# Two stacked attention layers on one core: the attention output turned by VectorE in 32x32 blocks, and a different split of the row maxima in late steps

## The chip, the cores and the metric

The kernel runs on one core of a Trainium2 chip. The time is that of one execution on the device, in microseconds. Before the change three runs gave 238.85, 239.07 and 240.08 us, median 239.07.

The core's engines work side by side and each takes its instructions in order: TensorE (PE, matmuls and transposes), VectorE (DVE), ScalarE (ACT), GpSimd (POOL) and the sync engine (SP, here only for DMA). They wait for each other on semaphores that the kernel sets by hand.

## What is computed

The input x is 16 sequences of 128 tokens with 128 features, in float32. Layer 0, with 16 heads of 8 features, a mask, a gate on a second input (context), and a feed-forward part of width 512:

```
t   = layer_norm(x) * g1 + be1
q, k, v = t @ Wq.T + bq, t @ Wk.T + bk, t @ Wv.T + bv        # 16 heads
p   = softmax(q k^T / sqrt(8) + (1 - mask) * -1e9)
x2  = x + (p v) @ Wo.T + bo + ctx @ Wg.T + bg
x3  = x2 + relu((layer_norm(x2) * g2 + be2) @ W1.T + b1) @ W2.T + b2
```

Layer 1 takes its queries from x3 and its keys and values from the context:

```
q, k, v = x3 @ Wq1.T + bq1, ctx @ Wk1.T + bk1, ctx @ Wv1.T + bv1
y   = layer_norm(softmax(q k^T / sqrt(8)) v @ Wo1.T + bo1 + x3) * gamma + beta
```

## The kernel before

**Steps.** A batch n is one sequence in one layer: n = 0 to 15 is layer 0, n = 16 to 31 layer 1. Two batches make a group G = n // 2; G = 0 to 15. The order of all work is written out by hand, for each engine, in `early_step(n)` for n up to 20 and `late_step(n)` for n = 21 (`LATE`) to 31 (`LAST`), and then a tail. `divmod(n, 2)` gives m and odd; work for whole groups hangs on m and on whether n is odd.

**One batch's attention.** The 16 heads are four units r of four heads each. `scores(n)` makes four matmuls with 32 rows each, one per unit, into the PSUM banks S0 to S3. DVE's `scores_max(n, r)` takes one head at a time (four instructions a unit): it adds the mask (layer 0), copies the scores to `t_sb` and keeps the row maximum in `mx`. GpSimd's `subtract(n, r)` subtracts the maximum for a whole unit (128x512). TensorE's `turn(n, r)` transposes the unit with four transposes into a PSUM bank, and ScalarE's `exps(n, r)` writes the exponentials to `p_sb`. In early steps units 0, 2 and 3 are turned into bank E and unit 1 into bank S0, so each turn into E waits for the exponentials of the last one. `turn(n, 2)` and `turn(n, 3)` are issued in step n+1. `values(n)` sums exponentials times values (32 matmuls, 32 columns each) into bank O, transposed: it lies with head features on the partitions, and one extra column per head carries the sum of the exponentials. In early steps it is the last of step n+1, in late steps it is in the middle of step n+2.

**The output's way.** Before, bank O goes through five instructions on three engines: ScalarE's `o_out` copies it to `oT` (L562), TensorE's `o_turn` transposes both halves (L279), DVE's `normalise` inverts the sums (L751) and multiplies (L753) to `o_n`, `o_back` transposes back (L284), and ScalarE's `a_out` copies to `aT` and adds the values' bias (L569). `attn_out(G)` (L421, L422, L424) multiplies `aT` by the output weights, and for layer 0 adds the gate's matmul.

**Work around it.** For the layer norms: `stats_of_x`, `sum_x2`, `stats_of_x2`, `norm_shift` on DVE, `rstd_of_a`, `rstd_of_b`, `biased_x`, `biased_x2`, `biased_x3` and `mask_bias` on GpSimd. `v_project(m)` (L358 or L361) makes the values of group m+1 and, in layer 0's rear part, also turns x3 (L365); ScalarE's `v_out(m)` copies both out of bank D0 (L642, L646). `hidden_a`, `hidden_b`, `ff` are the feed-forward part; `qk` the projections to keys and queries; the sync engine's `place_k` copies the keys into block form.

ScalarE's early step is: `o_out(n-2)`, `exps(n-1, 2)`, then `v_out(m)` if n is odd or `xn_out` if even, `exps(n-1, 3)`, then the first half of the hidden layer or `norm_b`, `a_out(n-2)`, `exps(n, 0)`, `exps(n, 1)` and the rest.

Of the kernel before, what the change touches and what calls it, by code (L numbers as in the profile page):

```python
# [22 lines left out]

NT, OW, VW = NH // 2, HD + 1, 32
# [9 lines left out]
def build(nc, x, ctxT, mask, w, vecs, rows, out):  # L34
    with ExitStack() as es:
# [10 lines left out]
        s_ident, s_zero, s_ones, s_og = sem("ident_made"), sem("kbd_zeroed"), sem("v_aug_set"), sem("bias_og_made")  # L46
# [21 lines left out]
        s_sub_last, s_OP_last, s_x2_last = sem("last_unit_subtracted"), sem("last_attn_out_ready"), sem("last_x2_made")  # L68
# [9 lines left out]
        bias_og = sb("bias_og", [128, 128])  # L78
        expo = sb("expo", [128, 2])
# [59 lines left out]

        def turn_bank(n, r):  # L140
# [11 lines left out]
        out_bank = lambda n: S_ps[n - (LAST - 1)] if n >= LAST - 1 else O_ps  # L152

# [61 lines left out]
        def _(pe):  # L215
            mm, transpose = nc.tensor.matmul, nc.tensor.transpose

            def scores(n):
# [9 lines left out]
                if n > 0:  # L228
                    pe.wait_ge(s_max, UN * n)
                    if not late(n - 1):  # L230
                        pe.wait_ge(s_exp, UN * (n - 1) + 2)
                for r in range(UN):
                    tile = slice(32 * r, 32 * r + 32)
                    mm(S_ps[r][:].rearrange("p (h k) -> p h k", h=UH), q_sb[tile, par, half(b)], kbd[tile, par, :, half(b)],  # L234
                       start=True, stop=True).then_inc(s_S, 1)

            def values(n, halves=(0, 1)):
# [6 lines left out]
                if 0 < n < LAST - 1:  # L244
                    pe.wait_ge(s_aT, n)
# [30 lines left out]
            def o_turn(n):  # L276
                pe.wait_ge(s_oT, n + 1)
                for c in range(2):
                    last = transpose(out_bank(n)[:, half(c)], oT[:, half(c)], ident[:])  # L279
                last.then_inc(s_oturn, 1)  # L280

            def o_back(n):
                pe.wait_ge(s_on, n + 1)
                transpose(out_bank(n)[:, half(0)], o_n[:, :, :].rearrange("p h d -> p (h d)"), ident[:]).then_inc(s_oback, 1)  # L284

            def turn_xn(G):

                pe.wait_ge(s_xn, G + 1)
                if G >= 3:
                    pe.wait_ge(s_x2, G - 2)  # L290
# [4 lines left out]
            def turn_xn2(G):  # L295
# [5 lines left out]
                if NORM_IN_D0 <= G < NG - 4:  # L301
                    pe.wait_ge(s_x2, G + 2)
                    if any_group(G + 5):
                        pe.wait_ge(s_q, G + 5)
                elif G >= NG - 4:
                    pe.wait_ge(s_aT, LAST - 1)
                    pe.wait_ge(s_y, G - NG0)
# [4 lines left out]
            def turn_last(b):  # L312

                pe.wait_ge(s_xn_last, b + 1)
                transpose((E_ps, D_ps[1])[b][:, half(0)], xn[:, half(b)], ident[:]).then_inc(s_R2_last, 1)

            def qk(G):
# [17 lines left out]
                if G - 4 >= SUM_IN_D0:  # L335
                    pe.wait_ge(s_x2, G - 3)
# [57 lines left out]

            def attn_out(G):
                bank = sum_bank(G)
                if G >= SUM_IN_D0:

                    if G < NG - 2:
                        if any_group(G + 3):  # L400
                            pe.wait_ge(s_vaug, G + 4)
                        pe.wait_ge(s_x2, G)
                        if G - 2 >= NORM_IN_D0:
                            pe.wait_ge(s_y, G - 2 - NG0 + 1)
                    else:
                        pe.wait_ge(s_max, UN * N - 1)

# [674 lines left out]
```

## Time and profile before

| | |
|---|---|
| median of 3 runs | 239.07 us |
| the profiled execution | 239.35 us |
| its span, first to last instruction | 237.6 us |
| TensorE busy | 222.9 us, 2424 matmuls |
| GpSimd busy | 181.7 us |
| VectorE busy | 161.2 us |
| ScalarE busy | 154.3 us |
| mean granted TensorE clock | 0.989 |

In the profile a line is named L and its number, a transfer or tile by the program's name. Timeline rows give start, length, engine, line, operation, output and input, and in brackets the idle time before it and what ended that. A row of the table by stretch gives the stretch and its length, then the busy time and number of instructions of PE, its weight loads (PEld), DVE, ACT and POOL, the granted TensorE clock as a share of 2.4 GHz, the DMA share and GB/s. Starts and ends of matmuls overlap, since they are pipelined. The waits and the chain are inferred from semaphores.

### The profile page before, as it was taken

How to read it: one execution, taken by the hardware profiler on the slowest of the kernel's cores; microseconds unless marked ns; L12 is line 12 of the kernel's file. 1: busy time of each engine (PE TensorE's matmuls, PEld its weight loads, DVE VectorE, ACT ScalarE, POOL GpSimd, SP SyncE). 2: the span in 40 equal slices, each digit the busy share in tenths (PEclk: the TensorE clock that was granted, in tenths of full speed). 3: DMA queues.
4: the chain of work that ended last, by engine and by line, in shares of the span. 5: the costliest groups of instructions: out<-in, count | busy, mean ns of one | idle time of the engine just before them, and what ended most of it. 6: DMA issues, size and time to landing. Idle time of an engine off the chain costs nothing.

```text
span 237.6 us, 7483 instructions
## 1 busy us (share of the span) xinstructions
PE 222.9 (94%) x2424; PEld 174.0 (73%) x2424; DVE 161.2 (68%) x1260; ACT 154.3 (65%) x349; POOL 181.7 (76%) x233
## 2 busy tenths in 40 slices
PE   7978888999999999999999999999999999999862
PEld 7765565779887797878878788787677767776741
DVE  3276777667776687656766567667778887879572
ACT  2456656678767777677674776756666767767633
POOL 3779988968888888778876578576877978688851
PEclk9999999999999999999999999999999999999995
DMA  6502910000000000000000000000000101010002
GB/s 187 201 0 65 318 40 6 26 0 4 22 3 22 4 3 23 1 24 3 0 26 0 19 6 7 22 3 23 4 22 4 47 6 44 11 36 1 25 25 66
DMA packets 7670, 8.03 MB, mean 34 GB/s; under 512 B 1616, under 2 KB 6992, under 8 KB 7632
## 3 DMA queue, kind: packets, MB, share of 16 engines
q1 hardware_dynamic: 7344, 7.28, 9.3%
q8 instruction: 20, 0.33, 0.6%
q10 hardware_dynamic: 288, 0.27, 0.3%
q14 instruction: 18, 0.15, 0.2%
HBM read 4.53 MB, written 1.05 MB: 24 GB/s over the span
## 4 chain that ended last, share of the span: by engine, by line
PE 88%; DVE 4%; ACT 2%; issue 2%; POOL 2%; POOLq 0%; ACTq 0%; DVEq 0%
PE E L273 16%; PE S L234 14%; PE O L251 13%; PE D L391 6%; PE D L273 4%; PE S L273 4%; PE D L343 3%; PE O L439 3%; PE D L383 3%; PE D L374 3%; PE O L279 3%; PE D L344 3%; PE O L284 2%; DVE t_sb L740 2%; PE D L422 2%
## 5 line engine op out<-in xcount | busy, mean ns | idle before, releaser
L928 POOL TENSOR_TENSOR t_sb<-t_sb,mx 128x512 f32<-128x512 f32 x127 | 130.1, 1042 | 30.6 <-DVE t_sb L742 16.8
L556 ACT ACTIVATE p_sb<-E 128x512 f32<-128x512 f32 x85 | 50.8, 598 | 40.9 <-PE E L273 39.6
L740 DVE CUSTOM_DVE_ANT_0 t_sb<-S,mb 128x128 f32<-128x128 f32 x256 | 57.1, 285 | 25.4 <-PE S L234 25.4
L742 DVE TENSOR_SCALAR_CACHE_REDUCE t_sb<-S 128x128 f32<-128x128 f32 x256 | 56.1, 286 | 17.2 <-PE S L234 17.2
L273 PE MATMUL E<-ident,t_sb 128*128 128x128 f32 x340 | 52.7, 278 | 2.8 <-ACT p_sb L556 2.5
L273 PEld LDWEIGHTS E<-ident,t_sb 128*128 128x128 f32 x340 | 37.4, 141 | 21.8 <-issue 14.1
L234 PE MATMUL S<-kbd,q_sb 32*128 32x512 f32 x256 | 36.5, 639 | 0.0
L251 PE MATMUL O<-p_sb,v_aug 128*32 128x128 f32 x960 | 32.4, 276 | 0.0
L251 PEld LDWEIGHTS O<-p_sb,v_aug 128*32 128x32 f32 x960 | 24.4, 109 | 4.8 <-issue 3.3
L742 DVE DVE_READ_ACCUMULATOR t_sb<-S 128x1 f32 x256 | 21.2, 83 | 0.0
L740 DVE DVE_READ_ACCUMULATOR2_ANT mx<- 128x1 f32 x256 | 21.2, 83 | 0.0
L562 ACT ACTIVATE oT<-O 128x256 f32<-128x256 f32 x30 | 11.5, 384 | 8.9 <-PE O L251 8.9
L391 PE MATMUL D<-wT,hT 128*128 128x128 f32 x128 | 16.9, 275 | 0.0
L569 ACT ACTIVATE aT<-O,vec 128x128 f32<-128x128 f32 x30 | 10.9, 364 | 7.2 <-PE O L284 7.1
L391 PEld LDWEIGHTS D<-wT,hT 128*128 128x128 f32 x128 | 15.6, 192 | 0.0
L651 ACT ACTIVATE hT<-D,vec 128x256 f32<-128x256 f32 x32 | 13.7, 489 | 2.2 <-PE D L374 2.2
L234 PEld LDWEIGHTS S<-kbd,q_sb 32*128 32x128 f32 x256 | 10.0, 182 | 5.9 <-issue 5.4
L273 PE MATMUL D<-ident,t_sb 128*128 128x128 f32 x88 | 13.3, 274 | 0.0
L556 ACT ACTIVATE p_sb<-D 128x512 f32<-128x512 f32 x22 | 13.1, 596 | 0.0
L556 ACT ACTIVATE p_sb<-S 128x512 f32<-128x512 f32 x21 | 12.7, 604 | 0.0
L273 PE MATMUL S<-ident,t_sb 128*128 128x128 f32 x84 | 12.6, 273 | 0.0
L279 PE MATMUL O<-ident,oT 128*128 128x128 f32 x60 | 11.7, 276 | 0.8 <-ACT oT L562 0.8
(127 smaller groups left out, 366.0 us busy)
## 6 DMA issues: line engine op xcount, KB each, us to landing
kbd<-k_sb SPq DMA_DIRECT2D x60, 32.0 KB, 1.8
x_all<-in_x SPq DMA_DIRECT2D x8, 128.0 KB, 4.3
m_all<-in_mask SPq DMA_DIRECT2D x8, 128.0 KB, 4.4
cT<-in_ctxT SPq DMA_DIRECT2D x2, 512.0 KB, 5.5
out_dram<-y_out SPq DMA_DIRECT2D x7, 128.0 KB, 1.9
wT<-in_w SPq DMA_DIRECT2D x1, 640.0 KB, 5.6
rep<-in_rows ACTq DMA_DIRECT2D x1, 256.0 KB, 4.0
wT<-in_w SPq DMA_DIRECT2D x1, 256.0 KB, 3.0
```

What stands on the lines that cost most here:

```text
L234: mm(S_ps[r][:].rearrange("p (h k) -> p h k", h=UH), q_sb[tile, par, half(b)], kbd[tile, par, :, half(b)], start=True, stop=True).then_inc ...
L251: last = mm(out_bank(n)[VW * j:VW * (j + 1), half(xx)], pair[:, VW * y:VW * (y + 1)], p_sb[:, (UN * n + r) % RP, half(i)], start=(y == 0), ...
L273: last = transpose(turn_bank(n, r)[:, half(i)], t_sb[:, u % RT, i], ident[:])
L279: last = transpose(out_bank(n)[:, half(c)], oT[:, half(c)], ident[:])
L391: last = mm(D_ps[0][:, half(b)], hT[:, j, half(b)], W(W_2 + j), start=(j == 0), stop=(j == NJ - 1))
L556: A(p_sb[:, u % RP], turn_bank(n, r)[:], ACT.Exp).then_inc(s_exp, 1)
L562: A(oT[:], out_bank(n)[:, 0:NT * VW], ACT.Copy).then_inc(s_oT, 1)
L569: A(aT[:, G % 2, b], out_bank(n)[:, half(0)], ACT.Identity, bias=col(BV if first_layer(G) else BV1)).then_inc(s_aT, 1)
L651: last = A(hT[:, j0 + j], D_ps[bank][:, j * TG:(j + 1) * TG], ACT.Relu, bias=col(B1 + j0 + j))
L740: last = V.tensor_tensor_reduce(t, s, mb[:, n % 2], 1.0, -3.4e38, ALU.add, ALU.max, top)
L742: last = V.tensor_scalar(t, s, 1.0, None, ALU.mult, ALU.max, accum_out=top)
L928: G_.tensor_tensor(t, t, mx[:, u % RT].unsqueeze(2).to_broadcast([128, UH, S]), ALU.subtract).then_inc(s_sub, 1)
```

## The change

1. `o_out`, `o_turn`, `o_back` and `a_out` are gone. The value columns and output weights are laid out in another order by the host (`turned`), so that the output can be turned by transposes of 32x32 blocks. `normalise(n)` on DVE is now: a block transpose of bank O to `o_t`, the reciprocal, the product, and a block transpose to `aT`.
2. The values' bias can't be added on ScalarE any more. It is spread once (`spread_bv`), multiplied by the output weights once (`project_bv`, two matmuls) and added into the row biases (`add_bias`).
3. The output projections of both layers are now summed in the second half of bank O (`sum_at`), except group 14. For groups 13, 14 and 15 the residual is added by a matmul with the identity, and the statistics read PSUM directly.
4. In early steps the order changes. TensorE: in odd steps `attn_out(m-1)` moves from near the end of the step to behind `turn(n-1, 2)`, and `v_project(m)` from ahead of `turn(n-1, 3)` to behind it. DVE: `normalise(n-2)` moves to the start of the step, `sum_x2`, `stats_of_x2` and `stats_of_x` between the maxima of units 1 and 2, the shifts to the end. GpSimd: the roots move behind the subtractions of units 0 and 1. ScalarE's order stays.
5. In late steps unit 1's four maxima are one `tensor_reduce`, and its scores are copied to `t_sb` by ScalarE (`copy_scores`, between `exps(n-1, 2)` and `exps(n-1, 3)`); GpSimd's subtraction of unit 1 waits for that. `attn_out(m-2)` moves ahead of `v_project(m)`.
6. In the tail `norm_b(13)` moves from GpSimd to ScalarE and the roots of the last groups are regrouped.

The core of the diff:

```diff
             def values(n, halves=(0, 1)):
...
                 if 0 < n < LAST - 1:
-                    pe.wait_ge(s_aT, n)
+                    pe.wait_ge(s_oT, n)
...
+                if n >= 2 and n < LAST - 1:
+                    pe.wait_ge(s_x2, summed_before(n))
...
         @block.tensor
             def early_step(n):
...
                 if odd:
-                    if n > 0:
-                        v_project(m)
+                    if any_group(m - 1):
+                        attn_out(m - 1)
                 else:
...
-                if any_batch(n - 2):
-                    o_turn(n - 2)
                 if any_batch(n - 1):
                     turn(n - 1, 3)
-                if odd and first_layer(m - 2):
-                    hidden_a(m - 2)
+                if odd and n > 0:
+                    v_project(m)
+                    if first_layer(m - 2):
+                        hidden_a(m - 2)
                 elif not odd and first_layer(m - 3):
                     ff(m - 3, 1)
-                if any_batch(n - 2):
-                    o_back(n - 2)
                 if any_batch(n):
                     turn(n, 0)
                     turn(n, 1)
                 if odd:
                     if first_layer(m - 2):
                         hidden_b(m - 2)
-                    if any_group(m - 1):
-                        attn_out(m - 1)
...
             def late_step(n):
...
-                if n > LATE:
-                    o_back(n - 3)
                 turn(n - 1, 2)
...
                 if odd:
+                    if LATE_SUM <= m - 2:
+                        attn_out(m - 2)
                     if NORM_IN_D0 <= m - 4:
                         turn_xn2(m - 4)
                     v_project(m)
                 elif any_group(m + 1):
                     qk(m + 1)
-                o_turn(n - 2)
                 turn(n, 0)
                 turn(n, 1)
-                if odd and SUM_IN_D0 <= m - 2 and n < LAST:
-                    attn_out(m - 2)
...
         @block.scalar
+            def copy_scores(n):
+                u = UN * n + COPIED
+                act.wait_ge(s_max, u + 1)
+                act.wait_ge(s_turn, u - RT + 1)
+                A(t_sb[:, u % RT].rearrange("p h k -> p (h k)"), S_ps[COPIED][:], ACT.Copy).then_inc(s_copy, 1)
...
             def late_step(n):
                 m, odd = divmod(n, 2)
-                if n > LATE:
-                    a_out(n - 3)
                 exps(n - 1, 2)
+                copy_scores(n)
                 exps(n - 1, 3)
-                o_out(n - 2)
...
         @block.vector
             def scores_max(n, r):
                 u = UN * n + r
                 dve.wait_ge(s_S, u + 1)
+                if late(n) and r == COPIED:
+                    dve.wait_ge(s_sub, u - RT + 1)
+                    V.tensor_reduce(mx[:, u % RT], S_ps[r][:].rearrange("p (h k) -> p h k", h=UH), mybir.AxisListType.X, ALU.max
+                                    ).then_inc(s_max, 1)
+                    return
...
             def normalise(n):
-                dve.wait_ge(s_oturn, n + 1)
-                if n > 0:
-                    dve.wait_ge(s_oback, n)
+                G, b = divmod(n, 2)
+                dve.wait_ge(s_V, n + 1)
...
+                V.transpose(o_t[:].rearrange("p (q x e) -> p q x e", q=4, x=2),
+                            out_bank(n)[:, 0:NT * VW].rearrange("p (x q e) -> p q x e", x=2, q=4)).then_inc(s_oT, 1)
+                dve.wait_ge(s_oT, n + 1)
...
-                V.reciprocal(rv, nv[:, :, :, HD]).then_inc(s_rden, 1)
+                V.reciprocal(rv, ov[:, :, :, HD]).then_inc(s_rden, 1)
...
+                dve.wait_ge(s_on, n + 1)
+                if G >= 2:
+                    dve.wait_ge(s_OP, G - 1)
+                V.transpose(aT[:, G % 2, b], o_n[:]).then_inc(s_aT, 1)
...
             def early_step(n):
...
+                if any_batch(n - 2):
+                    normalise(n - 2)
                 if any_batch(n):
                     scores_max(n, 0)
...
                     scores_max(n, 1)
...
+                if not odd and first_layer(m + 2) and m >= 0:
+                    stats_of_x(m + 2)
+                if odd and any_group(m - 1):
+                    sum_x2(m - 1)
+                    stats_of_x2(m - 1)
...
         @block.gpsimd
             def early_step(n):
...
-                if odd and first_layer(m + 2) and m + 2 > 1:
-                    rstd_of_a(m + 2)
-                if not odd and any_group(m - 2):
-                    rstd_of_b(m - 2)
                 if any_batch(n):
                     subtract(n, 0)
                     subtract(n, 1)
...
+                if not odd and first_layer(m + 2) and m >= 0:
+                    rstd_of_a(m + 2)
+                if odd and any_group(m - 1):
+                    rstd_of_b(m - 1)
```

## Rows read from the trace of the kernel before

**Rows 1.** The page, part 1: busy time and share of each engine.

```profile
PE 222.9 (94%) x2424; PEld 174.0 (73%) x2424; DVE 161.2 (68%) x1260; ACT 154.3 (65%) x349; POOL 181.7 (76%) x233
```

**Rows 2.** The page, part 4: the chain of work that ended last.

```profile
PE 88%; DVE 4%; ACT 2%; issue 2%; POOL 2%; POOLq 0%; ACTq 0%; DVEq 0%
```

**Rows 3.** Busy time in stretches: steps 13, 14, 19, 24, 25, and the end.

```profile
104.43:112.11 7.68, 7.68 (x85) 6.20 (x85) 4.83 (x37) 5.11 (x13) 5.83 (x8) 1.00 0.06 19
112.11:119.36 7.25, 7.25 (x85) 5.92 (x85) 4.74 (x39) 4.76 (x11) 5.88 (x8) 1.00 0.00 0
...
149.23:156.46 7.23, 7.23 (x81) 5.75 (x81) 4.83 (x37) 5.12 (x13) 4.78 (x5) 1.00 0.06 20
...
179.08:184.45 5.37, 5.37 (x67) 3.93 (x67) 4.67 (x37) 3.13 (x8) 3.93 (x5) 1.00 0.01 2
184.45:189.92 5.47, 5.47 (x71) 4.18 (x71) 4.55 (x39) 3.84 (x9) 5.04 (x7) 1.00 0.16 51
...
217.39:237.60 20.21, 13.05 (x160) 9.21 (x160) 11.31 (x65) 10.30 (x24) 11.08 (x17) 0.87 0.11 34
```

**Rows 4.** The chain in order of time: start, length, what; step 13.

```profile
106.75 0.22 PE O L279 x2
...
108.36 0.11 PE O L284
```

**Rows 5.** Timeline of step 13 (odd), TensorE and ScalarE, up to step 14's scores.

```profile
104.36 1.14 PE L234 MATMUL S<-kbd,q_sb 32*128 32x512 f32 x8
...
105.92 0.61 PE L358 MATMUL D<-wT,tT 128*128 128x128 f32 x4
...
106.79 0.41 ACT L642 ACTIVATE v_aug<-D 128x256 f32<-128x256 f32 x1
...
106.86 0.63 PE L273 MATMUL E<-ident,t_sb 128*128 128x128 f32 x4
...
107.08 0.38 ACT L646 ACTIVATE x3T_all<-D 128x256 f32<-128x256 f32 x1
...
107.53 0.60 ACT L556 ACTIVATE p_sb<-E 128x512 f32<-128x512 f32 x1
...
108.31 0.60 PE L273 MATMUL E<-ident,t_sb 128*128 128x128 f32 x4
...
112.04 1.14 PE L234 MATMUL S<-kbd,q_sb 32*128 32x512 f32 x8
```

**Rows 6.** Timeline of step 14 (even): first maximum, two subtractions, turn of unit 1.

```profile
113.20 0.29 DVE L740 CUSTOM_DVE_ANT_0 t_sb<-S,mb 128x128 f32<-128x128 f32 x1 [0.83 <-PE S L234]
...
114.21 2.13 POOL L928 TENSOR_TENSOR t_sb<-t_sb,mx 128x512 f32<-128x512 f32 x2 [0.67 <-DVE mx L740]
...
116.59 0.60 PE L273 MATMUL S<-ident,t_sb 128*128 128x128 f32 x4
```

**Rows 7.** Groups of instructions by form on DVE: busy, mean ns, idle before.

```profile
L753 DVE TENSOR_TENSOR o_n<-O,rden 128x128 f32<-128x128 f32 x30 | 8.7, 291 | 1.0
L751 DVE RECIPROCAL rden<-O 128x16 f32<-128x16 f32 x30 | 7.6, 253 | 0.1
L785 DVE TENSOR_TENSOR x<-D,x_all 128x256 f32<-128x256 f32 x8 | 3.4, 425 | 11.2 <-PE D L422 11.2
L798 DVE TENSOR_TENSOR t_sb<-S,mx 128x512 f32<-128x512 f32 x1 | 0.7, 691 | 0.0
```

**Rows 8.** Timeline of step 24 (late): first and last instruction of the maxima.

```profile
180.17 0.29 DVE L742 TENSOR_SCALAR_CACHE_REDUCE t_sb<-S 128x128 f32<-128x128 f32 x1 [0.63 <-PE S L234]
...
183.55 0.08 DVE L742 DVE_READ_ACCUMULATOR t_sb<-S 128x1 f32 x1
```

**Rows 9.** Timeline of step 31: its scores, last exponentials of batch 30, values of 30.

```profile
217.32 1.14 PE L234 MATMUL S<-kbd,q_sb 32*128 32x512 f32 x8
...
219.69 0.59 ACT L556 ACTIVATE p_sb<-D 128x512 f32<-128x512 f32 x1
...
220.42 1.06 PE L251 MATMUL S<-p_sb,v_aug 128*32 128x128 f32 x32
```

More of the change, by code:

```diff
@@ L138, in build @@
         late = lambda n: n >= LATE
+        COPIED = 1
+        copies = lambda n: n - LATE + 1
         def turn_bank(n, r):
@@ L229, in scores @@
                     pe.wait_ge(s_max, UN * n)
-                    if not late(n - 1):
+                    if late(n - 1):
+                        pe.wait_ge(s_copy, copies(n - 1))
+                    else:
                         pe.wait_ge(s_exp, UN * (n - 1) + 2)
@@ L274, in turn @@
                 last.then_inc(s_turn, 1)
[L276 to L284, printed above, removed]
             def turn_xn(G):
                 pe.wait_ge(s_xn, G + 1)
-                if G >= 3:
-                    pe.wait_ge(s_x2, G - 2)
+                if G >= 4:
+                    pe.wait_ge(s_hTa, G - 3)
                 for b in range(2):
@@ L422, in attn_out @@
                         last = mm(bank[:, half(b)], aT[:, G % 2, b], W(W_O), start=False, stop=True)
+                    elif G >= NG - 3:
+                        mm(bank[:, half(b)], ident[:], x3b_all[:, G - NG0, half(b)], start=True, stop=False)
+                        last = mm(bank[:, half(b)], aT[:, G % 2, b], W(W_O1), start=False, stop=True)
                     else:
@@ L715, in _ @@
             exps(LAST, 3)
-            a_out(LAST - 2)
-            o_out(LAST)
-            a_out(LAST - 1)
+            xn2_out(NG - 5)
             xn2_out(NG - 4)
-            a_out(LAST)
+            norm_b(NG - 3)
             xn2_out(NG - 3)
@@ L900, in _ @@
                     late_step(n)
-            sum_x2(NG - 3)
             stats_of_x2(NG - 3)
-            sum_x2(NG - 2)
             normalise(LAST)
-            sum_last(0)
-            stats_three()
-            sum_last(1)
-            stats_one()
+            norm_shift(mv_b, rstd_b, nmr_b, NG - 3, s_rstb, s_nmrb)
+            dve.wait_ge(s_OP, NG - 1)
+            stats_c_of(1, 0, [sum_at(NG - 2)[:, half(b)] for b in range(2)])
+            dve.wait_ge(s_OP_last, 1)
+            stats_c_of(2, 2, [last_sum(0)])
+            dve.wait_ge(s_OP_last, 2)
+            stats_c_of(3, 3, [last_sum(1)])
             norm_shift(mv_c, rstd_c, nmr_c, 0, s_rstc, s_nmrc)
@@ L926, in subtract @@
                 pool.wait_ge(s_max, u + 1)
+                if late(n) and r == COPIED:
+                    pool.wait_ge(s_copy, copies(n))
                 t = t_sb[:, u % RT]
@@ L991, in early_step @@
                 m, odd = divmod(n, 2)
-                if odd and first_layer(m + 2) and m + 2 > 1:
-                    rstd_of_a(m + 2)
-                if not odd and any_group(m - 2):
-                    rstd_of_b(m - 2)
                 if any_batch(n):
@@ L998, in early_step @@
                     subtract(n, 1)
-                if not odd and first_layer(m - 2):
-                    biased_x2(m - 2)
+                if not odd and first_layer(m + 2) and m >= 0:
+                    rstd_of_a(m + 2)
+                if odd and any_group(m - 1):
+                    rstd_of_b(m - 1)
                 if any_batch(n):
@@ L1008, in early_step @@
                     biased_x3(m - 3)
+                if not odd and first_layer(m - 2):
+                    biased_x2(m - 2)
                 if n == 1:
[L1010 to L1014 removed]
+                    pool.wait_ge(s_bsum, 2)
+                if odd and n > 0 and first_layer(m):
                     biased_x(m)
```

244 lines of the change are left out of this document (117 added, 127 removed).

## The prediction

> **What bounds the kernel now.** I read the page's busy line first: TensorE is busy 222.9 of 237.6 us, GpSimd 181.7, VectorE 161.2, ScalarE 154.3 [rows 1]. Busy matmuls alone prove nothing, so next the chain of work that ended last: 88% of it is TensorE [rows 2]. Then the table by stretch, one stretch for each step n (from one step's score matmuls to the next's) [rows 3]: in layer-0 and layer-1 steps alike TensorE is busy for the whole stretch at a granted clock of 1.00, the 2.4 GHz level. Only the last 20.21 us show it at 13.05. So a matmul taken away shortens a step, if what was hidden behind TensorE stays hidden. The timelines say how well it is hidden, and that decides this case.
>
> All times below are against the profiled execution, 239.35 us (span 237.6 and 1.75 around it), 0.28 above the median of 239.07.
>
> **What is removed.** Each step loses two matmuls of `o_turn` and one of `o_back`: 0.22 + 0.11 us of TensorE [rows 4]. Over 32 steps that is 10.6 us. Eight matmuls of 0.11 come back (two for `project_bv`, four and two for the residuals of groups 13 to 15): 0.9. Net -9.7 us if TensorE stays the bound everywhere. ScalarE loses `o_out` and `a_out`; it was not the bound.
>
> **What moves in early steps (the costly part).** In odd steps TensorE's order was scores, `turn(n-1,2)`, `v_project`, `o_turn`, `turn(n-1,3)`, `hidden_a`, `o_back`, `turn(n,0)`. It becomes scores, `turn(n-1,2)`, `attn_out`, `turn(n-1,3)`, `v_project`, `hidden_a`, `turn(n,0)`. ScalarE's order is untouched: `exps(n-1,2)`, `v_out`, `exps(n-1,3)`. So the exponentials of unit 3 stand behind `v_out`, which waits for `v_project`, and `turn(n,0)` must wait for those exponentials, as both use bank E.
> Step 13, counted from its scores at 104.36 [rows 5]: `v_project` starts at 1.56, `v_out` 0.87 later, the x3T copy 0.29 after that, the exponential 0.45 after that, and it lasts 0.60. From the start of `v_project` to its end that is 2.21 us. Before, `turn(n,0)` started at 3.95, 0.18 after this exponential's end, so there was no slack to give away.
> After: `turn(n-1,2)` to 1.56; `attn_out` 8 matmuls, 0.89, some 0.13 late because it now waits for `aT` of the same step (below), to 2.59; `turn(n-1,3)` 0.44; `v_project` starts at 3.03; exponential ends at 5.24; `turn(n,0)` at about 5.35. The rest of the step was 112.04 - 108.31 = 3.73 with `attn_out`'s 0.89 in it, so 2.84 now. Step: 5.35 + 2.84 = 8.19, against 7.68: **+0.5 us** for each of steps 7, 9, 11, 13, 15, 17: +3.0. Step 19 had only 4 matmuls of `attn_out` and took 7.23 [rows 3]; its `turn(n-1,3)` still has to wait for `exps(n-1,2)`, at 2.5 as before, so it ends near 8.14: +0.9. Steps 1, 3 and 5 lack the x3T copy and partly `hidden_a`; by the same sums I take +0.65 for the three, and 0.1 for `project_bv(0)`.
>
> **DVE's new work.** `normalise` was a reciprocal (253 ns) and a product (291 ns), in the middle of the maxima. It is now block transpose of 128x256 from PSUM, reciprocal, product, block transpose of 128x128, each waiting for the one before, and it stands first in an early step. No row shows a transpose on DVE. Nearest: 128x256 from PSUM to SBUF takes 425 ns and a 128x128 product 291 ns [rows 7]. From below, bare element time (the slope between those two: 134 ns for 128 more elements) gives 0.27 and 0.13; from above, half that rate, 0.69 and 0.42. I take 0.43 and 0.29, the rows themselves. With the waits: 0.46 + 0.28 + 0.32 + 0.21 = 1.27 us, against 0.5 before (range 0.95 to 1.7).
> The Trainium skill (VectorE: DVE Perf Modes, The three transpose paths) gives 311 ns for a bf16 128x128 on VectorE against 390 ns on TensorE and advises TensorE where the result may lie in PSUM; by its figure the second transpose would be an estimated 0.02 us dearer. No row here shows one.
> Cover: the scores need 1.16 us until the first maximum can start (112.04 to 113.20, idle before it ended by the scores) [rows 5, 6]. `normalise` starts 0.14 after the scores do, so the first maximum starts at 1.41: **0.25 late**. Behind it stand GpSimd's two subtractions (2.17 to 4.30) and `turn(n,1)` (4.55) [rows 6]. After: subtractions end at 4.54, `turn(n,1)` at 4.70. In odd steps that is hidden (5.79). In even steps 14 to 20 it turns the gain into 4.70 - 4.55 = +0.15 each; in steps 6 to 12, which had one more pair of transposes ahead, about -0.1 each; in 2 and 4 together about +0.5. Sum +0.7. Moving `rstd_a`, `rstd_b` and `biased_x` on GpSimd and `stats_of_x`, `sum_x2` and the shifts on DVE costs nothing: GpSimd is busy 11.7 us in a pair of steps and DVE 9.6 plus 1.5, of some 15.4 [rows 3], and the root no longer stands ahead of the subtractions.
> Early steps in all: 3.0 + 0.9 + 0.75 + 0.7 = **+5.3 us**.
>
> **Late steps (n from 21).** The 16 maxima with their four-unit loop take 3.46 us (180.17 to 183.63) [rows 8]. Unit 1's four in one reduction: the nearest row is 128x512 from PSUM at 691 ns [rows 7]; bounds 0.53 (512 elements by the slope above) and 0.85 (the four of now). I take 0.62 for the slot, so 3.2 in all. The Trainium skill (same page, Rules for kernel authors) calls `tensor_reduce` the slowest VectorE operation and says to restructure; by one element per cycle an estimated 0.53 us plus its fixed part. The row that speaks against that rule is the present 0.85 for four short ones. ScalarE's copy, as an exponential of that size 0.60 us [rows 5], starts at 2.7 and ends at 3.3; GpSimd's second subtraction starts about 0.15 later than now and ends at 4.4, just under TensorE's 4.51 for `turn(n,1)`.
> DVE per pair of steps: 2 x (3.2 + 1.27) + 0.75 (statistics) + 0.6 (sum, shift) = 10.3; TensorE 10.84 - 0.66 = 10.2. DVE becomes the equal of TensorE, and I expect 10.23 for a pair, -0.3 a step. Step 21 also loses a wait (-0.5), step 30 gains nothing. Sum: -0.5 - 9 x 0.28 + 0.1 = **-2.9 us**.
>
> **Tail.** In step 31 `values(30)` started 3.1 us after the scores, right behind `exps(30,3)` (219.69, 0.59 long) [rows 9]. Those exponentials now stand behind the copy: they end near 3.9, and `values(30)` and all behind it start 0.9 late. `attn_out(13)` moved ahead of `turn(31,0)` costs 0.9, less 0.33. Against this the last chain loses `o_turn`, `o_back`, two copies, two sums and GpSimd's `norm_b(13)`: last statistics about 1.7 us sooner. Net **-0.2 us**.
>
> Sum: +5.3 - 2.9 - 0.2 = +2.2 us: 241.55 profiled, **241.3 us** as a median.
>
> **The rivals.**
> A: the wait on `exps(n-1,3)` does not bite, TensorE stays the bound in odd steps. Then ten odd steps give -0.33 each in place of +4.65: 241.3 - 8.0 = 233.3; with DVE's delay hidden as well, about 231. For it: TensorE is busy in every slice. Against: the 0.18 us between exponential and `turn(n,0)` [rows 5]. 0.20, ends faster.
> B: the transposes are cheap (0.27 and 0.13): even steps lose 0.3 less each, and odd ones the 0.13: 241.3 - 3.3 = 238.0, no difference. With half of that, 239.6. 0.15.
> C: the transposes run at half rate: +0.4 in every early step and, as DVE then needs 11.1 for a late pair, +0.4 there: 241.3 + 11 = 252. Decides from 0.1 us above my price. 0.08.
> D: the late gain does not come (reduction at 0.85, or the copy holds up unit 3's exponentials): 241.3 + 2.9 = 244.2. 0.10.
> That the change does not do what it says is excluded by the diff: the calls are gone.
>
> **How the numbers follow.** Forecast case 0.47 (its own range 240 to 243.5). Range 236 to 244.5: it leaves out most of C and the deep end of A. Less than 0.5% (1.2 us) either way counts as no change, about what a measurement can tell. Faster: A and a little of B, 0.22. Same: B and the lower edge of the forecast, 0.17. Slower: 0.61.
>
> **What the profile after would show.** Right: matmuls 88 fewer; in odd early steps TensorE idle before `turn(n,0)`, 0.8 us, ended by ScalarE's exponentials, step length 8.1 to 8.2; first maximum 1.4 us after the scores; late steps near 5.1 with DVE almost without idle time; `values(30)` waiting for ScalarE. Wrong: odd steps near 7.35 (A), a first maximum at 1.16 (B) or past 1.7 (C), late steps at 5.4 or more (D).

## The result, and the profile after

Four runs of the changed kernel gave 244.59 to 246.26 us, median **245.2**; before, 239.0 on the same chip: ratio 1.0254, interval 1.0206 to 1.0303. The change costs 6.2 us. The forecast had the sign and under half of the size (241.3), and its range ended at 244.5. The profiled execution took 244.88 us (span 243.0), against 239.35.

The page of the kernel after, parts 1 and 4, answers to [rows 1] and [rows 2]:

```profile
PE 220.0 (91%) x2344; PEld 163.4 (67%) x2344; DVE 186.6 (77%) x1250; ACT 142.7 (59%) x298; POOL 179.3 (74%) x230
PE 61%; DVE 20%; POOL 6%; ACT 6%; issue 5%; POOLq 0%; DVEq 0%; ACTq 0%
```

TensorE has 80 matmul instructions less, but its busy time fell by 2.9 us only, and its share of the chain that ended last fell from 88% to 61%. DVE went from 4% to 20%: it is 25 us busier and now sets the end of many steps.

Steps of the kernel after by stretch: 13, 14, 19, 24, 25 and the end, to be set beside [rows 3].

```profile
108.98:117.05 8.07, 7.60 (x82) 5.72 (x79) 5.96 (x43) 4.58 (x11) 5.74 (x9) 1.00 0.05 16
117.05:124.61 7.56, 7.22 (x82) 5.62 (x78) 5.34 (x37) 4.27 (x9) 6.00 (x9) 1.00 0.01 3
155.19:163.20 8.01, 7.35 (x78) 5.31 (x75) 5.96 (x43) 4.58 (x11) 5.44 (x7) 1.00 0.05 16
184.93:190.08 5.15, 5.15 (x62) 3.58 (x61) 5.05 (x31) 3.26 (x8) 4.13 (x5) 1.00 0.01 3
190.08:195.45 5.37, 5.28 (x65) 3.75 (x65) 5.23 (x34) 3.62 (x7) 5.01 (x7) 1.00 0.15 49
222.29:243.00 20.71, 13.02 (x163) 9.51 (x162) 12.86 (x63) 9.21 (x19) 9.74 (x15) 0.88 0.10 32
```

The granted clock is as before. Step 13 went from 7.68 to 8.07 us, step 14 from 7.25 to 7.56, step 24 from 5.37 to 5.15, step 25 from 5.47 to 5.37. With every step measured like this, from its score matmuls to the next step's, the difference adds up as follows (rounded):

| part (us, profiled executions) | forecast | measured |
|---|---|---|
| start to step 21 | +5.3 | +6.8 (169.4 against 162.6) |
| of it odd steps 7 to 17 | +3.0 | +3.0 |
| of it step 19 | +0.9 | +0.8 |
| of it steps 1 to 5 with the start | +1.25 | +1.5 |
| of it even steps 6 to 20 | +0.2 | +1.5 |
| steps 21 to 30 | -2.9 | -1.8 (52.9 against 54.7) |
| step 31 and the end | -0.2 | +0.5 (20.7 against 20.2) |
| around the span | 0 | +0.1 |
| sum | +2.2 | +5.5 |

Now the timelines. Step 13 of the kernel after, DVE up to the first maximum, then TensorE and ScalarE (compare [rows 5]):

```profile
108.98 1.14 PE L246 MATMUL S<-kbd,q_sb 32*128 32x512 f32 x8
109.12 0.45 DVE L747 STREAM_TRANSPOSE o_t<-O 128x256 f32<-128x256 f32 x1 [2.12 <-PE O L275]
109.61 0.25 DVE L752 RECIPROCAL rden<-o_t 128x16 f32<-128x16 f32 x1
109.90 0.29 DVE L754 TENSOR_TENSOR o_n<-o_t,rden 128x128 f32<-128x128 f32 x1
110.22 0.31 DVE L759 STREAM_TRANSPOSE aT<-o_n 128x128 f32<-128x128 f32 x1
110.46 0.25 DVE L736 CUSTOM_DVE_ANT_0 t_sb<-S,mb 128x128 f32<-128x128 f32 x1
...
112.02 0.61 PE L372 MATMUL D<-wT,tT 128*128 128x128 f32 x4
...
112.88 0.40 ACT L643 ACTIVATE v_aug<-D 128x256 f32<-128x256 f32 x1 [1.54 <-PE D L379]
...
113.43 0.60 ACT L563 ACTIVATE p_sb<-E 128x512 f32<-128x512 f32 x1
...
114.18 0.63 PE L297 MATMUL E<-ident,t_sb 128*128 128x128 f32 x4 [0.47 <-ACT p_sb L563]
```

`v_project` (L372) starts 3.04 us into the step and `turn(13,0)` (L297) at 5.20, kept waiting by the exponentials that stand behind `v_out` (L643). `normalise` begins 0.14 after the scores and the first maximum (L736) at 1.48. All of these starts are as forecast within 0.15 us; TensorE's idle time before `turn(13,0)` is 0.47, where the forecast had 0.8.

Step 14 of the kernel after, the same units (compare [rows 6]), and GpSimd:

```profile
117.05 1.14 PE L246 MATMUL S<-kbd,q_sb 32*128 32x512 f32 x8
...
117.72 0.72 POOL L979 TENSOR_TENSOR x_all<-x_all,bias_og 128x256 f32<-128x256 f32 x1
117.96 0.63 DVE L754 TENSOR_TENSOR o_n<-o_t,rden 128x128 f32<-128x128 f32 x1
...
118.62 0.31 DVE L759 STREAM_TRANSPOSE aT<-o_n 128x128 f32<-128x128 f32 x1
...
118.86 0.25 DVE L736 CUSTOM_DVE_ANT_0 t_sb<-S,mb 128x128 f32<-128x128 f32 x1
...
119.84 3.04 POOL L950 TENSOR_TENSOR t_sb<-t_sb,mx 128x512 f32<-128x512 f32 x3 [1.40 <-DVE mx L736]
...
121.93 0.66 PE L297 MATMUL S<-ident,t_sb 128*128 128x128 f32 x4 [0.34 <-POOL t_sb L950]
```

Here is what the forecast did not have: the same product (L754) takes **0.63 us instead of 0.29**. The first maximum starts at 1.81, GpSimd's first subtraction at 2.79, and TensorE waits for the second one before `turn(14,1)`, at 4.88 instead of 4.55.

DVE's groups by form, kernel after: busy, mean ns, idle before (compare [rows 7]).

```profile
L747 DVE STREAM_TRANSPOSE o_t<-O 128x256 f32<-128x256 f32 x30 | 13.5, 449 | 34.1 <-PE O L275 33.1 <-PE O L434 1.0
L759 DVE STREAM_TRANSPOSE aT<-o_n 128x128 f32<-128x128 f32 x32 | 10.0, 312 | 1.1
L754 DVE TENSOR_TENSOR o_n<-o_t,rden 128x128 f32<-128x128 f32 x32 | 15.2, 474 | 1.1
L726 DVE TENSOR_REDUCE mx<-S 128x4 f32<-128x512 f32 x11 | 7.5, 686 | 0.0
```

The two transposes, the great unknown of the forecast, cost 449 and 312 ns where it had 430 and 290. The product, which it took from [rows 7] as a known price, costs 474 instead of 291.

### The profile page after: what moved, and what is told of

Same layout as the page of the kernel before. It is cut to its first block, busy times and chain, and to the rows that moved or that the text cites. A ratio compares the mean times of both kernels' runs of the same rounds, so it can differ in the third digit from the quotient of the medians.

```text
span 243.0 us, 7274 instructions
## 1 busy us (share of the span) xinstructions
PE 220.0 (91%) x2344; PEld 163.4 (67%) x2344; DVE 186.6 (77%) x1250; ACT 142.7 (59%) x298; POOL 179.3 (74%) x230
## 4 chain that ended last, share of the span: by engine, by line
PE 61%; DVE 20%; POOL 6%; ACT 6%; issue 5%; POOLq 0%; DVEq 0%; ACTq 0%
PE E L297 12%; PE O L275 10%; PE S L246 8%; DVE t_sb L738 5%; POOL t_sb L950 5%; PE S L297 4%; ACT p_sb L563 4%; DVE o_n L754 3%; PE O L454 3%; PE D L397 3%; PE D L357 3%; DVE t_sb L736 2%; PE D L358 2%; DVE o_t L747 2%; PE D L405 2%
## 5 line engine op out<-in xcount | busy, mean ns | idle before, releaser
L563 ACT ACTIVATE p_sb<-E 128x512 f32<-128x512 f32 x85 | 50.8, 597 | 52.1 <-PE E L297 50.7
L297 PEld LDWEIGHTS E<-ident,t_sb 128*128 128x128 f32 x340 | 36.9, 141 | 39.5 <-POOL t_sb L950 24.5
L297 PE MATMUL E<-ident,t_sb 128*128 128x128 f32 x340 | 53.7, 280 | 9.7 <-ACT p_sb L563 9.3
L736 DVE CUSTOM_DVE_ANT_0 t_sb<-S,mb 128x128 f32<-128x128 f32 x256 | 56.0, 283 | 0.7 <-PE S L246 0.7
L738 DVE TENSOR_SCALAR_CACHE_REDUCE t_sb<-S 128x128 f32<-128x128 f32 x212 | 46.9, 285 | 2.8 <-PE S L246 2.7
L747 DVE STREAM_TRANSPOSE o_t<-O 128x256 f32<-128x256 f32 x30 | 13.5, 449 | 34.1 <-PE O L275 33.1
L736 DVE DVE_READ_ACCUMULATOR2_ANT mx<- 128x1 f32 x256 | 21.4, 83 | 0.0
L643 ACT ACTIVATE v_aug<-D 128x256 f32<-128x256 f32 x16 | 6.4, 402 | 19.4 <-PE D L379 11.4
L738 DVE DVE_READ_ACCUMULATOR t_sb<-S 128x1 f32 x212 | 17.8, 84 | 0.0
L754 DVE TENSOR_TENSOR o_n<-o_t,rden 128x128 f32<-128x128 f32 x32 | 15.2, 474 | 1.1
L297 PE MATMUL D<-ident,t_sb 128*128 128x128 f32 x88 | 13.8, 279 | 0.9 <-ACT p_sb L563 0.6
L297 PE MATMUL S<-ident,t_sb 128*128 128x128 f32 x84 | 13.2, 279 | 1.2 <-POOL t_sb L950 1.0
L563 ACT ACTIVATE p_sb<-D 128x512 f32<-128x512 f32 x22 | 13.1, 597 | 0.8 <-PE D L297 0.7
```

The costliest lines, as they stand in the source:

```text
L297: last = transpose(turn_bank(n, r)[:, half(i)], t_sb[:, u % RT, i], ident[:])
L563: A(p_sb[:, u % RP], turn_bank(n, r)[:], ACT.Exp).then_inc(s_exp, 1)
L736: last = V.tensor_tensor_reduce(t, s, mb[:, n % 2], 1.0, -3.4e38, ALU.add, ALU.max, top)
L738: last = V.tensor_scalar(t, s, 1.0, None, ALU.mult, ALU.max, accum_out=top)
L747: V.transpose(o_t[:].rearrange("p (q x e) -> p q x e", q=4, x=2), out_bank(n)[:, 0:NT * VW].rearrange("p (x q e) -> p q x e", x=2, q=4)).t ...
L754: V.tensor_tensor(o_n[:].rearrange("p (t y d) -> p t y d", y=2, d=HD), ov[:, :, :, 0:HD], rv.unsqueeze(3).to_broadcast([128, NT, 2, HD]), ...
```

## The experiments

Two theories to begin with. **The wait**: in odd steps ScalarE holds unit 3's exponentials behind `v_out`. **The product**: it is longer since its first operand lies in SBUF. Times are medians; every ratio is to the kernel before on the same chip. The runs stand on several chips, on which the kernel before took 238.8 to 239.4 us, and the stretch up to the first scores, which none of these edits touches, took 9.99 to 10.88 us in the profiled executions. So differences under a microsecond are read from the lengths of the steps, not from the medians. Line numbers differ by a few between the kernels.

**1. The exponentials first.** In the kernel after, ScalarE's odd early steps:

```diff
-                if odd:
-                    v_out(m)
-                elif first_layer(m + 1):
+                if not odd and first_layer(m + 1):
                     xn_out(m + 1)
                 if any_batch(n - 1):
                     exps(n - 1, 3)
+                if odd:
+                    v_out(m)
```

> The changed kernel with one swap on ScalarE: in odd early steps the exponentials of unit 3 stand ahead of the copy of the values, not behind it. Theory 1 (turn(n,0) waits in odd early steps for exponentials that stand behind a copy that waits for v_project): odd steps 7 to 19 fall from 8.07 to 8.40 us to about 7.4, step 1 by 0.8, the whole by 6 to 7 us, to about 238.5. Rival (the odd steps are long because attn_out now waits for aT and the maxima start late, behind normalise): the swap moves neither, odd steps stay above 8.0 and the whole within 1 us of 245.

Measured: 239.96 us, ratio 1.0031 (1.0018 to 1.0044), 5.2 below the kernel after, less than the 6 to 7 expected. Steps 13, 15 and 17 fell from 8.07 to 7.41. The waits of TensorE on exponentials of bank E, in the table of waits (us in all, times, longest), first of the kernel after, then of this one:

```profile
PE E L297 <- ACT p_sb L563: 9.3, 17, 1.1
```

```profile
PE E L297 <- ACT p_sb L563: 3.7, 8, 0.8
```

The wait stood where the forecast put it. Even steps did not gain; with the new phase some even lost: step 6 went from 7.77 to 8.14, and step 16 from 7.23 to 7.72, where the product, 0.29 in the kernel after, now met an instruction of GpSimd and took 0.78.

**2. The reciprocals in PSUM.** The reciprocals go into the unused part of the bank that has just been read, so the product has one operand in SBUF and one in PSUM. Nothing else is changed but the waits that guard the bank.

```diff
                 if 0 < n < LAST - 1:
-                    pe.wait_ge(s_oT, n)
+                    pe.wait_ge(s_on, n)
...
-                rv = rden[:].rearrange("p (t y) -> p t y", y=2)
+                rv = out_bank(n)[:, 0:NH].rearrange("p (t y) -> p t y", y=2)
```

> The changed kernel with the inverted sums written to bank O in PSUM, so that the product of normalise reads one operand from SBUF and one from PSUM. Theory 2 (a DVE instruction with both tensors in SBUF waits while GpSimd runs one of its own with both in SBUF): the product takes 0.29 us in every step, where it takes 0.59 in late steps and up to 0.63 in early ones now; DVE frees 0.3 us in each of these steps; late steps from 5.15 to 5.4 down to about 5.15, even early steps 0.3 shorter, the whole 2.5 to 3.5 us less, about 242. Rival (the strided view of the turned block is slow to read from SBUF): the product still takes 0.6 us and nothing moves.

Measured: 241.39 us, 1.0098 (1.0071 to 1.0125), 3.8 below. DVE's group of the product in this kernel:

```profile
L754 DVE TENSOR_TENSOR o_n<-o_t,O 128x128 f32<-128x128 f32 x30 | 8.6, 287 | 1.0
```

287 ns, and 286 to 289 in each single execution. Step 8 fell from 7.80 to 7.46, step 14 from 7.56 to 7.23, late steps to a steady 5.15 (21: 5.35; 27 and 29: 5.44). Steps 13, 15 and 17, where the product had been short already, stayed at 8.07 or 8.08.

**3. Both.**

> Both edits together. Theories 1 and 2: their gains add, as one is in odd and the other in even and late steps: 9 to 10 us less than the changed kernel, 235 to 236, below the kernel before by some 3 us. If another engine is just behind (GpSimd's subtractions), odd steps stop above 7.4 and the sum is smaller, 237 to 238.

Measured: **235.17 us**, 0.9827 (0.9807 to 0.9848), 10.0 below the kernel after. The two savings alone add up to about 9: in run 1 the product still ran into GpSimd's work in even steps (its mean there is 503 ns), so part of what the wait gave was lost again.

**4. Without unit 1's part.** The reduction and ScalarE's copy are taken out of the kernel after, and with them the waits of TensorE and GpSimd for the copy; late steps use four maxima as before.

```diff
                 exps(n - 1, 2)
-                copy_scores(n)
                 exps(n - 1, 3)
...
-                if late(n) and r == COPIED:
+                if False:
```

> The changed kernel without its part on unit 1 in late steps: four maxima with the scores written by DVE as in units 0, 2 and 3, no copy on ScalarE. If late steps are bound by DVE: they grow by 0.15 to 0.2 us each, +1.7 us by step 31, and the tail gives back 0.9 as the exponentials of unit 3 no longer stand behind the copy: +0.5 to +1 in all. If they are bound by the copy (GpSimd's second subtraction waits for it): late steps get shorter, -1 us or more.

Measured: 247.34 us, 1.0341 (1.0306 to 1.0377), 2.1 above the kernel after, where 0.5 to 1 was expected. In the profiled executions the ten late steps grew by 2.6 us (52.9 to 55.4) and the end gave 0.5 back. (This execution also lost 1.3 us in step 1, which the edit does not touch: the granted clock there was 0.82.) Late steps 25, 27 and 29 took 6.28 to 6.32 in place of 5.4 to 5.6. Step 25 as a stretch, and its product:

```profile
191.99:198.31 6.32, 5.51 (x66) 3.79 (x65) 6.15 (x42) 2.73 (x6) 4.93 (x7) 1.00 0.13 42
```

```profile
192.45 1.04 DVE L751 TENSOR_TENSOR o_n<-o_t,rden 128x128 f32<-128x128 f32 x1
```

DVE is busy for 6.15 of the 6.32 us: it is the bound, and the reduction takes load off it. But part of the loss is again the product. Of the ten in late steps seven took 1.04 us and three 0.29, where all ten took 0.59 before: 2.3 us more.

**5. Normalisation later in even steps.** Run 3 with this on DVE:

```diff
-                if any_batch(n - 2):
+                if odd and any_batch(n - 2):
                     normalise(n - 2)
                 if any_batch(n):
                     scores_max(n, 0)
                     scores_max(n, 1)
+                if not odd and any_batch(n - 2):
+                    normalise(n - 2)
```

> As e3_both, and in even early steps normalise stands behind the maxima of units 0 and 1, as it did in the kernel before. Theory (in even early steps turn(n,1) waits for GpSimd's second subtraction, which is 0.25 us late because normalise delays the first maximum): steps 14, 16 and 18 fall from 7.23 us to about 7.0, steps 6 to 12 by 0.1 to 0.2, the whole by 1 to 1.5 us against e3_both (235.2), to about 234. Rival (even steps are bound by the chain of exponentials through bank E): no change within 0.3 us.

A miss: 244.28 us, 1.0194 (1.0131 to 1.0257), 9.1 above run 3. Step 4 grew from 7.23 to 11.59, steps 6, 8 and 10 by 1.0, steps 12 to 18 from 7.23 to 7.83. The cause in the timeline of step 8 of this kernel:

```profile
76.56 0.42 DVE L833 TENSOR_TENSOR x<-D,x2b 128x256 f32<-128x256 f32 x1
...
77.12 0.67 PE L357 MATMUL D<-tT,wT 128*128 128x256 f32 x2 [1.09 <-DVE x L833]
```

`sum_x3` (L833) is pushed back by the normalisation, and TensorE can't start `qk` (L357) before bank D is read. So DVE's even step has two deadlines: unit 1's maximum for `turn(n,1)`, and `sum_x3` for `qk`. Step 4's extra 4.4 us have another cause, `project_bv(1)` (L415), which waits there for a normalisation that now comes later:

```profile
40.11 0.77 PE L415 MATMUL O<-wT,bv_wide 128*128 128x128 f32 x2 [2.09 <-DVE o_n L754]
```

```profile
40.00:44.00 4.00, 3.11 (x13) 2.77 (x14) 3.10 (x24) 1.73 (x4) 3.20 (x6) 0.50 0.01 4
```

TensorE stands idle for 2.09 us, and from 40 to 44 us the granted clock is 0.50, the 1.2 GHz level: four transposes take 1.06 there instead of 0.60. In step 8 it was 1.00 again, so the clock has no part in the loss of the later steps.

**6. The end: in step 31 alone the exponentials ahead of the copy.** Run 3 with this on ScalarE:

```diff
                 exps(n - 1, 2)
-                copy_scores(n)
+                if n < LAST:
+                    copy_scores(n)
                 exps(n - 1, 3)
+                if n == LAST:
+                    copy_scores(n)
```

> As e3_both, and in step 31 alone the exponentials of unit 3 of batch 30 stand ahead of the copy of unit 1's scores. Theory (values(30) waits for those exponentials): values(30) starts 0.9 us sooner, the whole is 0.5 to 0.9 us less than e3_both, 234.4. Rival (the tail is bound by DVE's queue or by GpSimd): no change within 0.3 us.

Measured: 233.92 us, 0.9771 (0.974 to 0.9803), 1.2 below run 3. By the profiled executions 0.9 of that lies in step 31 and the end (20.50 to 19.57), the rest in the stretch before the first scores, by chance. Step 31 of the kernel after, from the scores on (compare [rows 9]):

```profile
222.29 1.14 PE L246 MATMUL S<-kbd,q_sb 32*128 32x512 f32 x8
...
225.25 0.60 ACT L569 ACTIVATE t_sb<-S 128x512 f32<-128x512 f32 x1 [0.59 <-DVE mx L726]
...
225.74 0.59 ACT L563 ACTIVATE p_sb<-D 128x512 f32<-128x512 f32 x1
...
226.38 1.08 PE L275 MATMUL S<-p_sb,v_aug 128*32 128x128 f32 x32 [0.92 <-ACT p_sb L563]
```

and of this run:

```profile
212.83 1.14 PE L246 MATMUL S<-kbd,q_sb 32*128 32x512 f32 x8
...
215.09 0.59 ACT L563 ACTIVATE p_sb<-D 128x512 f32<-128x512 f32 x1
...
215.82 1.06 PE L275 MATMUL S<-p_sb,v_aug 128*32 128x128 f32 x32
```

`values(30)` starts 4.09 us after the scores in the one and 2.99 in the other; before, it was 3.10.

**7. Runs 5 and 6 together.**

> Edits of e5_even_late and e6_tail together on e3_both. Their places lie apart, so the gains add: 1.5 to 2.4 us less than e3_both, about 233.2, 2.5% below the kernel before.

Measured: 242.81 us, 1.0164 (1.0118 to 1.0211). Also a miss, since run 5 was: its loss stays. The end's gain is again 0.9 (20.47 to 19.57); the rest of the 1.5 below run 5 is step 4, at 10.40 instead of 11.59.

**8. Unit 1's part alone**, put into the kernel before (reduction, copy, and the waits of TensorE and GpSimd on it).

```diff
                 exps(n - 1, 2)
+                copy_scores(n)
                 exps(n - 1, 3)
                 o_out(n - 2)
```

> The kernel before with the part on unit 1 alone (one reduction on DVE, the copy on ScalarE, in late steps). DVE is not the bound there (busy 4.67 of 5.37 us), so its 0.15 us a step bring nothing. If ScalarE's order counts, the copy delays unit 3's exponentials and with them o_out and o_turn: odd late steps grow by some 0.4 us, even ones by 0.1, and values(30) by 0.9: 2 to 3.5 us slower than the kernel before, 241 to 242.5. If ScalarE has room: within 0.5 us of the kernel before.

Measured: 240.81 us, 1.0069 (1.0045 to 1.0093): it costs 1.4, less than the 2 to 3.5 expected. By the lengths of the steps it costs 1.9 (late steps 1.1, the end 0.8). A late odd step of this kernel:

```profile
186.83 0.60 ACT L579 ACTIVATE t_sb<-S 128x512 f32<-128x512 f32 x1 [0.25 <-DVE mx L746]
187.33 0.59 ACT L560 ACTIVATE p_sb<-D 128x512 f32<-128x512 f32 x1
...
187.80 0.39 ACT L566 ACTIVATE oT<-O 128x256 f32<-128x256 f32 x1
...
188.25 0.44 PE L283 MATMUL O<-ident,oT 128*128 128x128 f32 x2 [0.21 <-ACT oT L566]
```

The copy (L579) delays `o_out` (L566), for which TensorE's `o_turn` (L283) waits. Steps 23 and 25 took 5.83 against 5.47; 27 and 29 stayed at 5.85. Without the new output path there is no DVE bound to relieve, only a longer queue on ScalarE.

**9. Normalisation behind `sum_x3`.** Run 6 with the normalisation of even steps from 6 on between the two deadlines and the last maximum:

```diff
-                if any_batch(n - 2):
+                if (odd or n < 6) and any_batch(n - 2):
                     normalise(n - 2)
...
                     sum_x3(m - 3)
+                if not odd and n >= 6:
+                    normalise(n - 2)
                 if any_batch(n):
                     scores_max(n, 3)
```

> As e6_tail, and in even early steps from 6 normalise stands between sum_x3 and the maximum of unit 3. e5 put it ahead of sum_x3, and qk waited 1.1 us for that sum. Theory (the first maximum is on the path in even steps, and sum_x3 is on it through qk): with both early, steps 6 to 18 fall by 0.1 to 0.2 us each, 0.8 to 1.4 us in all, to about 233. Rival (the maximum of unit 3, now last on DVE, sets when the next scores start): no gain, or up to 0.2 us a step slower.

Measured: 232.91 us, 0.9746 (0.9731 to 0.9762), 1.0 below run 6. Steps 6, 8 and 10 took 7.18 (7.63, 7.46 and 7.46 in run 3), 14 to 18 took 7.01 (7.23); step 20 lost 0.45. In all the steps gave 1.3.

**10. Run 3 without unit 1's part** (the edit of run 4).

> As e3_both, without the part on unit 1 in late steps. DVE then needs 2 x (3.46 + 1.27) + 1.35 = 10.8 us for a pair of late steps and TensorE 10.2: if DVE is the bound, late steps grow from 5.15 to about 5.4 from step 24 on, +1.5 to +2 us, less 0.9 in the tail, since unit 3's exponentials no longer stand behind the copy: +0.6 to +1.2 against e3_both. If the copy is what holds late steps at 5.15 where TensorE's sum is 5.04: steps 22 and 23 fall to 5.04.

A miss: 234.07 us, 0.9791 (0.9775 to 0.9808), 1.1 **below** run 3, where I had expected 0.6 to 1.2 above. Even late steps fell from 5.15 to 5.04, 25 rose from 5.15 to 5.38, 27 and 29 from 5.44 to 5.55: with 22 to 24 together 0.3 less. The end gave 0.9, the same as run 6's edit. DVE's need of 10.8 us for a pair, from which the growth was expected, did not show: the pairs took 10.1 to 10.6.

**11. The two best parts.** Run 10 with run 9's order in steps 6 to 18 only.

```diff
-                if any_batch(n - 2):
+                if (odd or not 6 <= n < 20) and any_batch(n - 2):
                     normalise(n - 2)
...
+                if not odd and 6 <= n < 20:
+                    normalise(n - 2)
```

> The run before last in this study (e10: exponentials ahead of the value copy, reciprocal in PSUM, no special unit 1) with the later normalisation of the run at 232.91 us in even steps 6 to 18, and step 20 left with normalisation first. Computes everything. Theory: the special unit 1 (one reduction, copy by ScalarE) is worth nothing once the product is short. Step 20 falls from 6.69 to 6.25 us, steps 6 to 18 stay at 7.0 to 7.2, late steps at 5.04 even and 5.4 to 5.6 odd (sum 51.8, against 52.1 with unit 1's special path), end stretch 19.6: 0.45 + 0.3 us below 232.91, so 232.2. Rival: unit 1's special path was paid for by other waits in the early part of e10 and matters here; then 233 or more.

Measured: **232.11 us** (231.7 to 232.51), 0.9703 (0.9675 to 0.9732): 3% below the kernel before, 13.1 us below the kernel after. Step 20 was 6.24 again. Its page, part 1:

```profile
PE 214.2 (93%) x2344; PEld 163.3 (71%) x2344; DVE 183.5 (80%) x1327; ACT 135.6 (59%) x287; POOL 178.6 (78%) x230
```

This is the gain that rival A had (8.0 us below the forecast, 233.3), reached by removing the waits instead of by their absence.

## Why the prediction was wrong, step by step

**"So a matmul taken away shortens a step, if what was hidden behind TensorE stays hidden": right.** It did not stay hidden. Run 11 shows what the removed matmuls are worth once most of it does: 7.0 us net of everything else (239.16 before on its chip, less 232.11). The net -9.7 us was 0.9 too good: the eight new matmuls are 16 instructions in the profile (80 fewer in all, not 88), since each of them stands there as two and each transpose as one.

**"What moves in early steps", odd steps: right, a little too dark.** The chain `v_project`, `v_out`, x3T copy, exponential, `turn(n,0)` was forecast at 3.03, 5.24 (end of the exponential), 5.35; it came at 3.04, 5.05, 5.20. The exponential started 0.25 after the x3T copy and not 0.45, so TensorE was idle for 0.47 and not 0.8. Steps 13, 15 and 17 grew by 0.39 against a forecast of 0.5, step 19 by 0.8 against 0.9. Steps 9 and 11 grew by 0.65 and 0.71, because there the long product came on top; that is why the sum of the six hit +3.0, and part of that agreement is luck. So is part of the next line of the table: the stretch before the first scores was 0.5 shorter in this execution, and step 1 grew by 0.7. Run 1 shows the wait itself: 5.2 us.

**"DVE's new work", the failed step.** The sum of 0.46 + 0.28 + 0.32 + 0.21 = 1.27 took the product's 0.32 from the row `o_n<-O,rden` of [rows 7]. That row has one operand in PSUM; after the change both lie in SBUF (`o_n<-o_t,rden`), and it is another form. I put bounds on the transposes, which I did not know, and none on the product, which I took to be known. It cost 0.29 us in 11 of its 32 executions and 0.33 to 0.79 in the other 21, which all ran beside a two-operand instruction of GpSimd. The excess over 0.29 adds up to 5.9 us of DVE time (32 x (474 - 291) ns), and removing it gave 3.8 us (run 2; 3.3 between the profiled executions, 244.88 to 241.60), as much as the whole miss of the profiled sum (244.88 - 241.55). That the two are equal is partly chance. Run 2 gives even steps 6 to 14 back 1.4 us, which covers the 1.3 missed in even steps, late steps 0.6 of 1.1 missed, and the end 0.2 of 0.7; the rest of its saving lies in steps 4, 5, 7, 9 and 11, where other terms of the forecast had been too dark, less 0.4 for a longer start by chance. The effect is rival C's, a longer normalisation, with another cause; its price of +0.4 in every step was too much, as steps 13 and 15 to 20 don't meet the collision at all.

The even steps tell it apart within one trace. In 16 and 18, where the product took 0.29, the steps took 7.23 and 7.22, under the 7.25 of before: there the forecast of +0.15 was too dark. In 6 to 14, where it took 0.44 to 0.63, they were 0.10 to 0.41 longer, where I had said -0.1 (6 to 12) and +0.15 (14). Run 2 bears it out: without the long product step 8 is at 7.46 and 14 at 7.23, within 0.1 of before.

**"Late steps": the maxima right, the balance wrong.** The maxima took 3.22 us in step 24 (186.09 to 189.31), forecast 3.2, and the reduction 686 ns. But all ten products in these steps took 0.59, so DVE needs 0.3 more for a step than I had counted. Steps 25 to 30 came at 5.29 to 5.58, where the forecast of 10.23 for a pair needs 5.12. Run 2 brings the sum of the ten steps from 52.9 to 52.3, run 3 to 52.1 and run 10, without the copy, to the forecast's 51.8. So of the 1.1 us missed here, 0.6 is the product, 0.2 went with run 1's edit (step 21) and 0.3 with the copy. Rival D named that copy; its direction came true with a tenth of its 2.9 us. The forecast's own sum also counts nine steps of 0.28 and so takes in step 30, of which it says that it gains nothing; that step took 5.30 instead of 5.03.

**"Tail": a term missed.** That `values(30)` would start 0.9 late was right (0.99), and run 6 shows that it costs the end 0.9. The end took 0.5 more instead of 0.2 less, so 0.7 of the gains credited to the last chain did not come. The product is 0.2 of that (run 2: 20.71 to 20.48); which waits took the other 0.5 I have not told apart.

**Unit 1's part, by itself.** It was forecast as a gain in late steps that the tail pays for in part. A gain it is only beside the long product (run 4: +2.1 without it). In the kernel before it costs 1.4 (run 8), in run 3 it costs 1.1, and beside run 6's edit it still costs the late steps 0.3 (52.1 against run 10's 51.8). It was a cure for a load on DVE that the output path had created.

## What to carry to other kernels

A price from the trace holds for the form it was read from, and the form includes where each operand lies: when a change moves an operand from PSUM to SBUF, price the instruction anew, and look at what GpSimd does at that moment. When work is moved on an in-order engine, go through the whole queue of that engine for deadlines (here unit 1's maximum, then `sum_x3`). In steps 14 to 18 the place behind the last deadline gave 7.01 us, the place ahead of the first 7.23 and the place between the two 7.83; in step 20 the place behind the last one cost 0.45. And before a change is dropped for its time, try its parts and its order one by one: here two reorderings, one operand in PSUM and unit 1's part taken out turned +2.5% into -3.0% (run 11).

## What the hardware showed

**VectorE's product waits for GpSimd's instruction to end.** GpSimd and the product in the kernel after, steps 11 and 16 and the end of step 23:

```profile
93.69 0.72 POOL L985 TENSOR_TENSOR x2b<-x,rep 128x256 f32<-128x256 f32 x1
94.00 0.55 DVE L754 TENSOR_TENSOR o_n<-o_t,rden 128x128 f32<-128x128 f32 x1
...
132.85 0.72 POOL L979 TENSOR_TENSOR x_all<-x_all,bias_og 128x256 f32<-128x256 f32 x1
133.59 0.29 DVE L754 TENSOR_TENSOR o_n<-o_t,rden 128x128 f32<-128x128 f32 x1
...
184.25 2.08 POOL L950 TENSOR_TENSOR t_sb<-t_sb,mx 128x512 f32<-128x512 f32 x2
184.84 0.59 DVE L754 TENSOR_TENSOR o_n<-o_t,rden 128x128 f32<-128x128 f32 x1
```

In the first the product ends at 94.56, 0.15 after GpSimd's 94.41. In the third GpSimd's first instruction of two ends at 184.25 + 1.04 = 185.29 and the product at 185.43, again 0.15 later (with the digits that the rows round off). It is so in all 21 collisions of this kernel: the product's end lies 0.146 to 0.152 us behind the end of the GpSimd instruction that it met, whenever it began. That is no slower rate but a wait for the other's end. In the second the GpSimd instruction is over at 133.57, the product starts 0.02 later, and takes 0.29. It can be the other way round, as in step 4 of run 1:

```profile
38.25 1.19 POOL L950 TENSOR_TENSOR t_sb<-t_sb,mx 128x512 f32<-128x512 f32 x1
38.26 0.29 DVE L754 TENSOR_TENSOR o_n<-o_t,rden 128x128 f32<-128x128 f32 x1
```

The two began within 3 ns of each other, the product took 0.29, and GpSimd's subtraction 1.19 instead of its usual 1.04.

The Trainium skill ("SBUF — State Buffer", section "Who interferes with whom") gives the rule: a VectorE instruction with two SBUF inputs contends with a GpSimd instruction that reads SBUF, since its second input comes through a read interface that both share; the one that starts first keeps it for its whole instruction and the other blocks; with at most one SBUF input (outside the two-port modes) there is no contention. The traces agree for GpSimd's TENSOR_TENSOR, by the ends above, by step 4 of run 1 and by run 2's steady 287 ns. They do not agree for every GpSimd instruction that reads SBUF, as the next case shows. By that rule the late steps' GpSimd share of [rows 3] (3.93 of 5.37 us) made a collision likely there.

**A product beside a GpSimd TENSOR_SCALAR** (one tensor in SBUF, two scalars per partition) took 0.29: it started at 229.44, and the first of two such instructions ran from 228.96 to 229.77. The product ended 0.04 before it, so it did not wait. By the rule above it should have, and the measurement decides. Runs 1 and 4 show the same in that place (0.29 each), and it is only that one place in the kernel; no run was made for it.

**Block transposes in float32.** 128x256 from PSUM to SBUF takes 449 ns and 128x128 within SBUF 312 ns. The Trainium skill ("VectorE: DVE Perf Modes", section "The three transpose paths") has 311 ns for a 128x128 in bf16; here float32 costs the same. All 32 of the 128x128 ones took 311 to 314 ns, whether GpSimd ran or not; they have one SBUF input.

**The reduction.** One `tensor_reduce` of 128x512 takes 686 ns, where four maxima with their accumulator reads fill 0.85. It frees DVE time, though it leaves the copy of the scores to someone else. The Trainium skill's word on `tensor_reduce` as the slowest VectorE operation ("VectorE: DVE Perf Modes", section "Rules for kernel authors"), which the prediction quotes, does not show here: a TENSOR_TENSOR of 128x512 took 691 ns [rows 7].
